# Which side of the second FFN decision comes first in TensorE's program

## What was changed

Decision 1, the second of the six, gets its general side written first (under the `If`) and its exact side second (under the `Else`). Decision 5 had this order already; decisions 0, 2, 3 and 4 keep the exact side first.

```diff
+GENERAL_FIRST = (1, len(LOOKS) - 1)
...
     def either_way(i, exact, general):
         te.wait_ge(freed["fl"], i + 1)
         some = te.value_load(lossy[0:1, i:i + 1], min_val=0, max_val=1)
         before = turn[0], dict(last_of), dict(uses)
-        first, second = (exact, general) if i < len(LOOKS) - 1 else (general, exact)
+        first, second = (general, exact) if i in GENERAL_FIRST else (exact, general)
         with te.If(some == 0 if first is exact else some != 0):
             first()
```

## The program it belongs to

```python
x = x + attn(layernorm(x), slope_rate, W_qkvu, W_out)     # 16 heads of 32, blocks of 64
h = layernorm(x)                                          # 4 x 1024 x 512
g = (h @ gate_w.T) * gate_s                               # gate_w, up_w: 1408 x 512, ternary
u = (h @ up_w.T) * up_s
x = x + ((silu(g) * u) @ down_w.T) * down_s               # down_w: 512 x 1408, ternary
```

## Where the time went without the edit

| what | before |
|---|---|
| time, median of 3 runs | 187.77 us (187.44 to 188.1) |
| profiled execution, its own time | 187.44 us |
| its span, slowest core (all 8: 183.6 to 185.6) | 185.6 us |
| mean granted TensorE clock, die 0 and die 1 | 0.997, 0.993 |
| PE busy | 172.9 us (93%), 1490 matmuls |
| DVE busy | 141.6 us (76%) |
| ACT busy | 128.9 us (69%) |
| share of PE in the chain that ended last | 66% |

### Profiler output for the unedited kernel

One profiled execution on the slowest core, in us unless ns is written; L12 is line 12 of the kernel. 1 busy time (PEld: TensorE's weight loads), 2 busy tenths in 40 slices (PEclk: granted clock), 3 DMA queues, 4 the chain that ended last, 5 costly groups with the idle time before them and its releaser, 6 DMA issues.

```text
span 185.6 us, 3889 instructions; the slowest of 8 cores (183.6 to 185.6 us)
## 1 busy us (share of the span) xinstructions
PE 172.9 (93%) x1490; PEld 116.5 (63%) x1490; DVE 141.6 (76%) x309; ACT 128.9 (69%) x216; POOL 56.4 (30%) x78
## 2 busy tenths in 40 slices
PE   7977999999999999999999998999999999989960
PEld 7972544566444455578685556958889889554630
DVE  3719779959998657987999699979999589970170
ACT  6499699699699677597889686585994698520000
POOL 2016040599401452763537514020213000000080
PEclk9999999999999999999999999999999999999997
DMA  6998724200652501662122390147000000000033
GB/s 180 213 294 322 269 90 127 99 4 14 212 182 94 180 0 28 220 177 91 62 62 57 103 269 27 29 146 230 0 4 0 0 5 0 4 4 0 4 117 117
DMA packets 5127, 18.70 MB, mean 101 GB/s; under 512 B 624, under 2 KB 880, under 8 KB 3952
## 3 DMA queue, kind: packets, MB, share of 16 engines
q1 hardware_dynamic: 4960, 18.35, 32.2%
q10 hardware_dynamic: 144, 0.02, 0.1%
HBM read 17.32 MB, written 1.05 MB: 99 GB/s over the span
## 4 chain that ended last, share of the span: by engine, by line
PE 66%; DVE 13%; ACT 8%; DMA 5%; POOL 2%; issue 2%; SPq 0%; ACTq 0%; POOLq 0%
PE main L440 14%; PE main L573 12%; PE main L477 10%; PE sc_ps L573 9%; PE main L731 8%; DMA raw<-w_k 5%; DVE kvq_up L1106 3%; PE sc_ps L440 2%; PE sc_ps L731 2%; PE main L418 2%; ACT att_h L765 2%; ACT kvq_up L765 2%; DVE xb L1073 1%; PE main L545 1%; ACT kvq_up L776 1%
## 5 line engine op out<-in xcount | busy, mean ns | idle before, releaser
L477 PE MATMUL main<-xto_region,kvq_up 128*128 128x512 f16 x84 | 18.4, 379 | 0.0
L731 PE MATMUL main<-stacks,att_h 128*128 128x512 f16 x66 | 14.7, 379 | 0.7 <-issue 0.7
L573 PE MATMUL main<-pre_v,gate_region 128*128 128x256 f16 x96 | 14.4, 272 | 0.7 <-DVE h L1359 0.4
L1519 POOL TENSOR_TENSOR xa<-xa,u_sb 128x512 f32<-128x512 f32 x3 | 3.8, 1265 | 35.4 <-DVE u_sb L1387 35.3
L573 PE MATMUL main<-pre_v,kvq_up 128*128 128x256 f16 x96 | 14.4, 273 | 0.0
L1106 DVE SCALAR_TENSOR_TENSOR kvq_up<-raw,w_scale,kvq_up 128x2048 f16<-128x2048 f32 (+2 forms) x7 | 12.0, 1727 | 3.1 <-ACT kvq_up L765 3.1
L477 PEld LDWEIGHTS main<-xto_region,kvq_up 128*128 128x128 f16 x84 | 8.2, 100 | 9.4
L1404 POOL TENSOR_TENSOR tmp<-kd_region,tmp 128x512 f16<-128x512 f32 x7 | 9.5, 1356 | 12.9 <-DVE xb L1073 7.7
L776 ACT ACTIVATE kvq_up<-raw 128x1024 bf16<-128x1024 f32 (+2 forms) x8 | 10.1, 1259 | 3.0 <-DMA raw<-w_k 3.0
L573 PE MATMUL sc_ps<-pre_v,kvq_up 128*128 128x256 f16 x80 | 12.0, 273 | 0.0
L573 PE MATMUL sc_ps<-pre_v,gate_region 128*128 128x256 f16 x80 | 12.0, 272 | 0.0
(11 more groups left out here) (227 smaller groups left out, 437.3 us busy)
## 6 DMA issues: line engine op xcount, KB each, us to landing
raw<-w_gate SPq DMA_DIRECT2D x2, 1024.0 KB, 5.7
raw<-w_up SPq DMA_DIRECT2D x2, 1024.0 KB, 5.8
xa<-x_pre SPq DMA_DIRECT2D x2, 512.0 KB, 6.5
raw<-w_v SPq DMA_DIRECT2D x2, 512.0 KB, 11.6
xb<-x_own SPq DMA_DIRECT2D x1, 1024.0 KB, 15.3
raw<-w_q SPq DMA_DIRECT2D x1, 1024.0 KB, 17.2
raw<-w_u SPq DMA_DIRECT2D x1, 1024.0 KB, 6.4
raw<-w_o SPq DMA_DIRECT2D x1, 1024.0 KB, 5.6
```

The costliest lines, as they stand in the source:

```text
L477: last = nc.tensor.matmul(ps[:], weight(m, s, c)[:, g * P:(g + 1) * P], a[w][:, c, :], start=(c == 0 and n == 0), stop=(c == DC - 1 and n ...
L573: last = nc.tensor.matmul(ps[:, i * HALF:(i + 1) * HALF], weight(m, w, c)[:, cc * P:(cc + 1) * P], x2t[part][:, cc, tok], start=(part == 0 ...
L731: last = nc.tensor.matmul(ps[:, a:b], h_t[s][:, c, tile(t)], weight("down", w, c)[:, a:b], start=(c == 0 and n == 0), stop=(c == FC - 1 an ...
L1519: nc.gpsimd.tensor_tensor(x2[:, t, a:b], x2[:, t, a:b], u_sb[:, t, a:b], ALU.add).then_inc(pool_final, 1)
```

## Timing with the edit

Slower: a run takes 3.3% more time than it did.

The changed kernel takes 193.92 us (median of 12 runs, 193.5 to 195.31) where the kernel before takes 187.74 us (12 runs): ratio 1.0332, 95% interval 1.0306 to 1.0358, or 6.2 us more. The forecast was 1.9 us more.

A forecast was written before the change was run, and what follows sets the result against it. TensorE was taken to bound the kernel where the change acts. The 187.77 us before, plus 1.9 us for fetching the target's code and 0 for the removed exit jump, gave 189.7 us, range 187.7 to 190.8 us.

The forecast's parts named there:

- That TensorE bounds this stretch, and a pause in it is paid at the end: From 125.40 to 159.06 us TensorE is busy 33.60 of 33.66 us, so a pause ahead is paid nearly in full.
- That a taken jump is cheap by itself, and costs when it leaves the code that is already on the core: The last decision's jump over 45 matmuls showed no idle time; decision 1's, over some 620, leaves code already on the core.
- That the fetch costs 1.05 to 2.3 us, likeliest 1.9: Ahead of the exact side, the target's code block must come before TensorE goes on: 1.05 to 2.3 us, estimate 1.9.
- That this is one pause: Only one wait was counted, ahead of the exact side of decision 1, at 1.9 us; no second one was mentioned.
- That the clock stays as it is: TensorE's clock is at full speed from 125.40 to 159.06 us before the change; no term for a clock change.
- That the exit jump taken away counts 0: At the exact side's end, the removed jump comes when TensorE has finished and output is still being stored: 0 us.

## Review

### Why the time rose three times as much as forecast

The main cause of the 6.2 us is a jump to code that had not been fetched. The side that all data take was put behind about 620 matmuls of code that nobody executes, and TensorE had to wait for its code, at a decision without slack. The branch instruction that took 0.08 us in the kernel before took 3.69 to 4.95 us on the 8 cores. With the same order of sides but one matmul between them it took 0.24 to 0.25 us and the pause was 0.53 to 0.61 us; with 24 between them, 1.98 to 2.96 us and 2.28 to 3.25 us; with all 620 the pause was 3.98 to 5.24 us.

*That TensorE bounds this stretch, and a pause in it is paid at the end.* Right. In the changed kernel TensorE was busy for 30.43 of 30.43 us behind the disturbed stretch; nothing of the pause was caught up.

*That a taken jump is cheap by itself, and costs when it leaves the code that is already on the core.* Right, and shown by the three distances above. The Trainium skill, page "Runtime: NRT & Kernel Launch", section "Instruction fetch mechanics", says that a taken branch to a target outside the small window already fetched has to wait for a DMA of that code. The measured waits agree. The same section says that the code is refilled in 16 KiB blocks. The trace agrees: 0.28 MB came in 17 packets. Distance is only a rough sign of such a wait: another jump of this program, over some 144 matmuls, took 0.29 us in the kernel before, and 3.31 to 3.86 us when 24 unexecuted matmuls had shifted the code.

*That the fetch costs 1.05 to 2.3 us, likeliest 1.9.* This is the step that failed: the term was mis-sized. The first pause alone grew from a median of 0.36 to 4.76 us, 4.4 us more. The price was taken from the transfer of one packet, about 1 us, or of one small load, 2.3 us. What was left out stands on both sides of the transfer: the target's packet started 0.94 to 2.15 us after the branch, and the branch ended another 1.36 to 1.46 us after the packet had landed. The kernel before already held such a jump, the one out of the exact side at its end over the same 620 matmuls: its branch took 3.29 to 3.84 us on the 8 cores. The forecast did not read it. The 1 MB load that begins at the same moment cost 0.6 us: with the load held back the median pause was 4.12 us for 4.76 and the kernel took 193.07 us for 193.92. In the traces the packet then started earlier; it did not move faster.

*That this is one pause.* Wrong by omission. The target lay close to the end of its packet, so after 8 matmuls the next packet was waited for, 1.30 to 2.52 us. With 24 unexecuted matmuls more ahead of the target this second pause was gone on all cores, though the moved borders brought one of 2.16 to 2.71 us at a later jump, where the kernel before has none, and the time was 195.22 us.

*That the clock stays as it is.* The forecast spoke only of the clock before the change. So this term was left out. From the later part of the first pause, or just behind it, the granted clock was at half (0.50) until 7 to 10 us after the first matmul, which cost 2.7 us in the median (what is left of the 4.36 us by which that stretch grew when the second pause is taken off). Within one execution of the kernel with the 24-matmul distance, two cores that kept their clock took 41.68 and 41.69 us for the stretch and the six that lost it 43.01 to 44.39 us.

*That the exit jump taken away counts 0.* Wrong, with the opposite sign. The time between VectorE's last instruction and the end of the span fell from 3.6 to 4.6 us before to 2.1 to 2.3 us after. The kernel before with nothing changed but a short jump out had 2.1 to 2.3 us there, and was 0.9% faster; its branch took 0.41 us where the long one took 3.29 to 3.84 us. The long jump began 2.7 us before TensorE's last matmul ended, so much of it was covered; but one more packet of code had to come behind its target, and on all 8 cores the span ended 2.47 to 2.53 us after the end of that packet. The forecast read the end by the engines' work alone.

The sum with measured terms (first pause, second pause, clock, end): 4.4 + 1.6 + 2.7 - 1.9 = 6.8 us in the profiled execution, for 6.95 us between the medians of the spans, and 6.2 us between the timed medians. The direction was right because the largest term had the right sign; the range, which ended at 190.8 us, rested on one price and no clock.

What stays open is what the target's packet waits for before it starts. It started 0.94 to 2.15 us after the branch in the changed kernel, 0.95 to 1.30 us after it without the 1 MB load, and 1.8 to 3.0 us after it with 24 matmuls (4.06 us of work) queued ahead of the decision. That last kernel took 194.81 us: its sequencer also reached the branch later, 3.2 to 3.8 us after the flag instead of 0.7 to 0.8 us.

### What to carry to other kernels

Write the side that will be taken so that it falls through, and look at both jumps of a decision, the one in and the one out: the long one out at the end of the program cost 2 us here though little of TensorE's work was left. A short side is no guarantee: with one matmul jumped over the pause grew by only 0.2 us, with 24 it was still 2 to 3 us, as their packet was only on its way, and a jump over 144 in another place took 0.3 us. The price need not be estimated where the kernel has such a jump already: the record of the branch instruction, in the view of its line, holds the wait. Price a far jump at a decision without slack by more than the transfer of its code: here 4 us of waiting, up to 2.5 us more if the target lies near the end of a packet, and 2 to 3 us for the half clock behind. As unexecuted code shifts all that follows, a change of its length should be judged by the branch records of every later jump, not only of its own: a pause can bear another engine's name, as the one at the first down piece did.

### What the runs showed of the hardware that was not expected

- A branch to code that isn't there ends 1.32 to 1.48 us after the end of the packet that it waits for: in 55 of 56 such jumps, in six kernels, at three different places (the last one 0.81 us). The shortest of these jumps with a packet of their own to start took 3.29 us.
- The same taken jump over some 144 matmuls took 0.29 us or 3.31 to 3.86 us, by nothing but 24 unexecuted matmuls more ahead of it, which also removed a pause of 1.30 to 2.52 us in another place.
- Matmuls queued ahead of a decision hid little of the fetch: with 4.06 us of them the target's packet started 5.5 to 6.4 us after the flag, with none 1.6 to 2.9 us after it, as the sequencer reached the flag late.
- A 1 MB load that began with the jump made the packet start later (up to 2.15 us after the branch, without the load at most 1.30 us). In the median it did not make the packet longer.
- The end of the kernel waited for the code behind TensorE's last jump: 4.1 us (median) behind VectorE's last instruction, 2.2 us with a short jump or none.
- Pauses of nearly the same length ended with either clock: in one execution two cores kept full speed behind pauses of 2.28 and 2.57 us, and six lost it behind pauses of 2.54 to 3.25 us.
